# Reordering TensorE's full fp32 products around the score and context products of a cross-attention loop

## The chip, the cores and the metric

The kernel runs on all 8 cores of one Trainium2 chip. Each core takes one half (128 tokens) of one of four sequences and shares nothing with the others. The metric is the device time of the slowest core, in microseconds (us).

## What is computed

A decoder layer on x (4 x 256 x 256) with a context of 4 x 1601 x 256, in three blocks with a layer norm behind each: a gated linear attention, an attention block, a feed-forward block with quantised weights. The change touches only the second, which in the reference reads (cut):

```python
q  = _ln(_fp8_linear_pertensor(ln_out, wq, wq_scale, q_in_scale).reshape(b, s, g, hpg, d), qln_w, qln_b)
k  = _ln(_fp8_linear_pertensor(ln_out, wk, ...).reshape(b, s, g, d), kln_w, kln_b)
v  = _fp8_linear_pertensor(ln_out, wv, ...).reshape(b, s, g, d)
core = _gqa(q, k, v).reshape(b, s, nh * d)
qx = _ln(_fp8_linear_pertensor(ln_out, wqx, ...).reshape(b, s, g, hpg, d), qxln_w, qxln_b)
kx, vx = jnp.split(jnp.einsum('bsi,oi->bso', cond, w_kv_x), 2, axis=-1)
kx = _ln(kx.reshape(b, sc, g, d), kxln_w, kxln_b)
xout = _gqa(qx, kx, vx.reshape(b, sc, g, d)).reshape(b, s, nh * d)
cat = jnp.concatenate([core, xout], axis=-1)
return jnp.einsum('bsi,oi->bso', _div_clamp_fp8(cat, proj_smooth), wproj) * (proj_in_scale * proj_w_scale)
```

There are 8 groups g of 2 query heads, each with one key and value head of 128. `_gqa` is a softmax over 256 own tokens (self) and over 1601 context rows (cross).

## The kernel before

The attention block, attention_two, is one loop over the 8 groups, written out by hand for each engine: every engine has its own list of steps, tied by semaphores. It is software-pipelined. While group g is scored, group f = g + 1 is projected, and the last two value products of group g - 1 are still to be done. The flag project is true for g = 1 to 6, more for g up to 6.

The context has 13 tiles of 128 rows (the last 65), in four units of 4, 4, 4 and 1 tiles. TensorE's steps are:
- scores(g, n, i): cross scores of head n, half i of the context, six products of 400 columns. Each fp32 factor is split into a high and a low fp32r part, and `three` (L139 to L141) adds high x high, high x low and low x high. It waits for qk_lo (VectorE's low part of the queries) and for the split keys (XT), when n is 0.
- self_scores(g) (L1458): two products of unsplit, full fp32 factors. The trace shows two records for each full fp32 product. It waits for its bank and for the query and key copies (QK).
- cross_values(g, m) (L1516): full fp32 products of the exponentials (turned, pT) with the values vx, one for each of the tiles of unit m.
- self_values(g) (L1487): two full fp32 products with v_self.
- self_turned (L1479), probs_turned (L1500), x_turned (L1451), qk_turned (L1442): transposes.
- x_projected(f, m): the context's keys and values of unit m, by `three`; inputs(f): own queries, keys, values; projected(g): output weights.

All of them write PSUM slots handed out in the order of a list (`order`, kept as it is by the change): slots 0 to 2 have two banks, slot 3 holds OX (the cross output), slot 4 the small tiles in the order T(g - 1, 3), SS(g), SP(g), OS(g), PJ(g - 1), X(f, 3). A step waits until the slot's last user has been released by the engine that read it. So self_scores(g) waits until ScalarE's probs_copied(g - 1, 3) has copied T(g - 1, 3) out of slot 4.

ScalarE (`act`) copies turned exponentials to pT (probs_copied, L1049, two buffers by m % 2), takes exponentials (self_exp L1027, cross_exp L1034), copies own inputs (inputs_copied, L1003 to L1006, with v_self last), drains the context projections (x_drained, L973 to L975), and makes high parts (high_group L721, x_turned L1022). At the start of group g it copies T(g - 1, 3) and T(g - 1, 2). VectorE takes row maxima (L1231), normalises the context keys (x_normed, L1171, with roots rx that GpSimd makes, L899) and makes low parts (x_split L1177, qk_split L1217 and L1219). GpSimd also makes the low parts of the weights (L727).

TensorE's order at the head and in the middle of a group, before:

```python
scores(g, 0, 0); self_scores(g); scores(g, 0, 1); cross_values(g - 1, 2)
scores(g, 1, 0); cross_values(g - 1, 3); self_turned(g); scores(g, 1, 1)
...
probs_turned(g, 1); x_projected(f, 2); cross_values(g, 0); x_projected(f, 3); x_turned(f, 0)
```

(for g = 0, self_scores stands first and there are no value products; for g = 1, probs_turned(0, 2) and probs_turned(0, 3) stand ahead of it).

Of the kernel before, what the change touches and what calls it, by code (L numbers as in the profile page):

```python
# [6 lines left out]
ALU, ACT, AX = mybir.AluOpType, mybir.ActivationFunctionType, mybir.AxisListType  # L7
P = 128
# [3 lines left out]
TT = T // P  # L12
# [53 lines left out]
class Slots:  # L66
# [12 lines left out]
    def at(self, *use):  # L79
        return self.psum[self.place[use][0]]  # L80
# [649 lines left out]
def attention_two(nc, sem, x_res, x_own, c, w_q, wmean, had, wb, const, nm, dram):  # L730
# [5 lines left out]
    with ExitStack() as ctx:  # L736
        sb = lambda name, shape, dt=F32: ctx.enter_context(nc.sbuf_tensor(name, shape, dt))
# [2 lines left out]
        xq_own, xq_all = sb("xq_own", [P, 2, KD, P], F32R), sb("xq_all", [P, 2, KD, T], F32R)  # L740
        wp_raw, wp = sb("wp_raw", [P, 4, D]), pair("wp", [P, 4, D])
        qk_raw, qk_self, q_full, q = sb("qk_raw", [P, 6, P]), sb("qk_self", [P, 4 * P]), sb("q_full", [P, 2 * P]), pair("q", [P, 2 * P])
        vs = sb("v_self", [P, TT, P])
        kx_raw, kx_sq = sb("kx_raw", [P, CT, P]), [sb(f"kx_sq{i}", [P, UNIT, P]) for i in range(2)]
        kx = pair("kx", [P, CPAD])
        vx = [sb(f"vx{i}", [P, CT, P]) for i in range(2)]
# [1 line left out]
        sT, pT = sb("sT", [P, TT, 2 * P]), [sb(f"pT{i}", [P, UNIT, 2 * P]) for i in range(2)]  # L748
# [215 lines left out]
        def _(act):  # L964
# [29 lines left out]

            def first_values_copied():
                sl.wait_full(act, "V", 0)
                sl.release(act.activation(vs[:], at("V", 0)[:, 0, 0:TT * P].rearrange("p (t d) -> p t d", t=TT), ACT.Copy), "V", 0)

            def inputs_copied(f):
                sl.wait_full(act, "P", f)  # L1000
                ps = at("P", f)
                kv = ps[:, 1].rearrange("p (t j d) -> p t j d", t=TT, j=2)
                act.activation(qk_raw[:, 0:4].rearrange("p h d -> p (h d)"), ps[:, 0], ACT.Copy)  # L1003
                act.activation(qk_raw[:, 4:6], kv[:, :, 0], ACT.Copy).then_inc(s["qk_copied"], 1)
                sl.wait_full(act, "OS", f - 1)
                sl.release(act.activation(vs[:], kv[:, :, 1], ACT.Copy), "P", f)  # L1006

            def qk_turned(f):


                sl.wait_full(act, "QK", f)
                if f:
                    act.wait_ge(s["qk_lo"], f)
                ps = at("QK", f)
                act.activation(q_full[:], ps[:, 0, 2 * P:], ACT.Identity, bias=ln[:, 5:6], scale=ln[:, 4:5]).then_inc(s["qk_turned"], 1)
                act.activation(qk_self[:, 0:2 * P], ps[:, 0, 0:2 * P], ACT.Identity, bias=ln[:, 1:2], scale=ln[:, 0:1])
                sl.release(act.activation(qk_self[:, 2 * P:], ps[:, 1, 0:2 * P], ACT.Copy), "QK", f)

            def x_turned(f, i):
                k0, k1 = half_cols(i)  # L1020
                sl.wait_full(act, "XT", f, i)
                act.activation(kx[0][:, k0:k1], flat(at("XT", f, i))[:, 0:k1 - k0], ACT.Copy).then_inc(s["kx_hi"], 1)  # L1022
# [22 lines left out]
            def probs_copied(g, m):  # L1045

                n, r = unit_rows(m)
                sl.wait_full(act, "T", g, m)
                sl.release(act.activation(pT[m % 2][0:r, 0:n].rearrange("p t n -> p (t n)"), flat(at("T", g, m))[0:r, 0:n * 2 * P], ACT.Copy), "T", g, m)  # L1049
# [44 lines left out]

            for g in range(GROUPS):
                f, more, project = g + 1, g + 1 < GROUPS, 0 < g < GROUPS - 1
                if g:
                    probs_copied(g - 1, 3)
                    probs_copied(g - 1, 2)
                if FF_FIRST_SUM <= g <= FF_SUMMED:  # L1100
                    ternary_size(g - FF_FIRST_SUM)
                elif FF_FIRST_ROUND <= g < FF_FIRST_ROUND + FF_WEIGHTS:
                    ternary_rounded(g - FF_FIRST_ROUND)
                elif g == FF_FIRST_ROUND + FF_WEIGHTS:
                    ternary_clipped(FF_WEIGHTS - 1)
                self_exp(g)
                cross_exp(g, 0)
                sl.wait_full(act, "SP", g)
                sl.release(act.activation(flat(sT), at("SP", g)[:, 0], ACT.Copy), "SP", g)
                cross_exp(g, 1)  # L1110
                if more:
                    inputs_copied(f)
                if more and not project:
                    x_turned(f, 0)
                    x_turned(f, 1)
                elif f + 1 < GROUPS:
                    high_group(act, wb, f + 1, "own")
                self_out(g)
                if project:
                    x_drained(f, 0)  # L1120
                if not more:
                    break
                sums_copied(g)
                probs_copied(g, 0)
                output_weights(g)
                if project:
                    x_drained(f, 1)
                probs_copied(g, 1)
                if FF_FIRST_ROUND <= g < FF_FIRST_ROUND + FF_WEIGHTS - 1:
                    ternary_clipped(g - FF_FIRST_ROUND)  # L1130
                if project:
                    x_drained(f, 2)
                    x_drained(f, 3)

                if project and f + 1 < GROUPS:
                    high_group(act, wb, f + 1, "ctx")
                if project:
                    x_turned(f, 0)
                    qk_turned(f)
                    x_turned(f, 1)  # L1140
                elif more:
                    qk_turned(f)
                    high_group(act, wb, f + 1, "own")
                    high_group(act, wb, f + 1, "ctx")
# [235 lines left out]
        def _(pe):  # L1380
# [73 lines left out]
            def self_scores(f):  # L1454
                sl.wait_free(pe, "SS", f)
                sl.wait_out(pe, "QK", f)
                for n in range(HPG):
                    m = pe.matmul(at("SS", f)[:, 0, n * T:(n + 1) * T], qk_self[:, n * P:(n + 1) * P], qk_self[:, 2 * P:], start=True, stop=True)  # L1458
                sl.filled(m, "SS", f)
# [22 lines left out]
            def self_values(g):  # L1482
                sl.wait_free(pe, "OS", g)
                sl.wait_out(pe, "SP", g)
                sl.wait_out(pe, "P" if g else "V", g)
                for a in range(TT):
                    m = pe.matmul(at("OS", g)[:, 0, 0:2 * P], vs[:, a], sT[:, a], start=a == 0, stop=a == TT - 1)  # L1487
                sl.filled(m, "OS", g)

            def probs_turned(g, m):  # L1490
# [55 lines left out]
            for g in range(GROUPS):  # L1546
                f, more, project = g + 1, g + 1 < GROUPS, 0 < g < GROUPS - 1
                if g == 1:
                    probs_turned(0, 2)
                    probs_turned(0, 3)  # L1550
                if g == 0:
                    self_scores(g)
                scores(g, 0, 0)
                if g:
                    self_scores(g)
                scores(g, 0, 1)
                if g:
                    cross_values(g - 1, 2)
                scores(g, 1, 0)
                if g:  # L1560
                    cross_values(g - 1, 3)
                self_turned(g)
                scores(g, 1, 1)
                if more:
                    inputs(f)
                self_values(g)
                if project:
                    x_projected(f, 0)
                elif more:
                    x_turned(f, 0)  # L1570
                    x_turned(f, 1)
                if not more:
                    break
                if g:
                    projected(g - 1)
                sums_spread(g)
                probs_turned(g, 0)
                if project:
                    x_projected(f, 1)
                if g == FF_SUMMED:  # L1580
                    sl.wait_free(pe, "TOT")
                    pe.wait_ge(s["ff_abs"], 3)
                    sl.filled(pe.matmul(at("TOT")[:, 0, 0:3], const["ones"][:], wsum[:, 0:3], start=True, stop=True), "TOT")
                probs_turned(g, 1)
                if project:
                    x_projected(f, 2)
                cross_values(g, 0)
                if project:
                    x_projected(f, 3)
                if project:  # L1590
                    x_turned(f, 0)
                if more:
                    qk_turned(f)
                cross_values(g, 1)
                if project:
                    probs_turned(g, 2)
                    probs_turned(g, 3)
                    x_turned(f, 1)
# [296 lines left out]
```

## Time and profile before

| | us |
|---|---|
| median of 3 runs | 434.8 (433.32 to 435.08) |
| profiled execution, its own time | 434.38 |
| span of its slowest core (core 7) | 432.7 |
| spans of the 8 cores | 429.1 to 432.7 |
| TensorE busy with products, of the span | 377.5 |
| VectorE, ScalarE, GpSimd busy | 289.8, 251.5, 228.7 |
| mean granted clock of TensorE, by core | 0.952 to 0.961 |

The attention block's loop lies between 166 and 400 us of the span. Times below are from the start of core 7's span. In the timeline a row is one instruction, or a run of like ones (xN), with its start, its duration, and the engine's idle time before it. TensorE's records overlap, so the distance from one start to the next (the pitch) is what a record costs, not its duration.

### The profile page before, as it was taken

What the parts mean: (1) busy time and instruction counts of PE and PEld (TensorE: products, weight loads), DVE (VectorE), ACT (ScalarE), POOL (GpSimd) and SP (SyncE); (2) the same over time, 40 slices, a digit from 0 to 9 for tenths busy, and PEclk for the clock granted to TensorE, in tenths of its full rate; (3) what the DMA queues carried; (4) which work ended last, traced back from release to release, by engine and by line L of the source; (5) the groups of instructions that cost most, each with busy time, mean ns of one, the idle gap of its engine ahead of it and who ended that gap; (6) DMA issues with size and microseconds to landing.
All of it is one profiled execution on the core that took longest, in us unless ns stands there. A gap on an engine that the chain in (4) does not pass through costs nothing. (4 is left out here: it accounts for less than half of the span.)

```text
span 432.7 us, 6862 instructions; the slowest of 8 cores (429.1 to 432.7 us)
## 1 busy us (share of the span) xinstructions
PE 377.5 (87%) x2572; PEld 346.5 (80%) x2572; DVE 289.8 (67%) x586; ACT 251.5 (58%) x449; POOL 228.7 (53%) x225
## 2 busy tenths in 40 slices
PE   1998899998858787899999999999999999979392
PEld 1988788997857786789899899899899899968251
DVE  2175759767667887758768768669669665653554
ACT  3435364452413746777677687678868877684122
POOL 1444839462834425678738737737737733733030
PEclk9999999999868899999999999999999999999766
DMA  7740470801003122004106006001321301010000
GB/s 194 235 158 0 152 242 1 245 2 48 2 0 100 51 94 100 2 2 171 73 1 211 34 0 238 8 0 51 109 87 50 121 11 42 0 48 2 0 0 14
DMA packets 7376, 31.34 MB, mean 72 GB/s; under 512 B 2096, under 2 KB 2224, under 8 KB 5040
## 3 DMA queue, kind: packets, MB, share of 16 engines
q1 hardware_dynamic: 7344, 30.91, 21.3%
q8 instruction: 21, 0.34, 0.3%
q14 instruction: 11, 0.09, 0.1%
HBM read 30.77 MB, written 0.13 MB: 71 GB/s over the span
## 5 line engine op out<-in xcount | busy, mean ns | idle before, releaser
L139 PE MATMUL b_slot<-wb_hi,ctx_features_hi 128*128 128x256 f32 (+1 forms) x208 | 62.5, 301 | 1.1 <-PEq L156 1.1
L140 PE MATMUL b_slot<-wb_lo,ctx_features_hi 128*128 128x256 f32 (+1 forms) x208 | 59.1, 284 | 0.0
L141 PE MATMUL b_slot<-wb_hi,ctx_features_lo 128*128 128x256 f32 (+1 forms) x208 | 58.7, 282 | 0.0
L1516 PE MATMUL b_slot<-pT,vx 128*128 128x256 f32 (+1 forms) x208 | 50.0, 379 | 0.0
L727 POOL TENSOR_TENSOR wb_lo<-wb_raw,wb_hi 128x1536 fp32r<-128x1536 f32 (+1 forms) x16 | 39.3, 2464 | 19.0 <-ACT wb_hi L721 19.0
L1516 PEld LDWEIGHTS b_slot<-pT,vx 128*128 128x128 f32 (+1 forms) x208 | 38.1, 190 | 3.8
L1231 DVE TENSOR_REDUCE mxp<-b_slot 128x1 f32<-128x800 f32 (+1 forms) x32 | 31.0, 986 | 15.1 <-PE b_slot L141 14.9
L139 PEld LDWEIGHTS b_slot<-wb_hi,ctx_features_hi 128*128 128x128 f32 (+1 forms) x208 | 39.0, 188 | 1.6 <-issue 1.3
L1034 ACT ACTIVATE probs_cross<-b_slot,mxx 128x800 f32<-128x800 f32 (+1 forms) x32 | 29.4, 926 | 17.8 <-DVE mxx L1235 17.4
L140 PEld LDWEIGHTS b_slot<-wb_lo,ctx_features_hi 128*128 128x128 f32 (+1 forms) x208 | 38.9, 187 | 0.6
L141 PEld LDWEIGHTS b_slot<-wb_hi,ctx_features_lo 128*128 128x128 f32 (+1 forms) x208 | 39.0, 188 | 0.0
L973 ACT ACTIVATE kx_sq<-b_slot 128x512 f32<-128x512 f32 (+1 forms) x32 | 16.6, 518 | 34.0 <-PE b_slot L141 34.0
L899 POOL TENSOR_TENSOR rx<-ssq,neg_half 128x8 f32<-128x8 f32 (+1 forms) x16 | 23.4, 1464 | 24.2 <-DVE ssq L1157 23.7
L1171 DVE TENSOR_TENSOR kx_raw<-kx_raw,rx 128x1024 f32<-128x1024 f32 (+2 forms) x24 | 24.6, 1050 | 11.8 <-POOL rx L899 11.8
L1049 ACT ACTIVATE pT<-b_slot 128x1024 f32<-128x1024 f32 (+1 forms) x32 | 27.0, 866 | 6.2 <-PE b_slot L1500 6.1
L1500 PE MATMUL b_slot<-ident,probs_cross 128*128 128x128 f32 (+1 forms) x208 | 26.9, 273 | 3.9 <-ACT probs_cross L1034 2.5
L1500 PEld LDWEIGHTS b_slot<-ident,probs_cross 128*128 128x128 f32 (+1 forms) x208 | 24.0, 141 | 6.2 <-issue 2.8
L700 POOL TENSOR_SCALAR wb_raw<-wb_raw,head_scale 128x256 f32<-128x256 f32 (+1 forms) x64 | 27.9, 459 | 0.0
L274 POOL TENSOR_TENSOR w_vg_lo<-vg_raw,w_vg_hi 128x2048 fp32r<-128x2048 f32 x4 | 18.1, 4537 | 18.2 <-ACT w_vg_hi L318 18.2
L139 PE MATMUL b_slot<-kx_hi,q_hi 128*128 128x400 f32 x64 | 26.2, 410 | 0.0
L1177 DVE TENSOR_TENSOR kx_lo<-b_slot,kx_hi 128x1024 fp32r<-128x1024 f32 (+1 forms) x16 | 15.7, 989 | 13.1 <-ACT kx_hi L1022 13.1
L1022 ACT ACTIVATE kx_hi<-b_slot 128x1024 fp32r<-128x1024 f32 (+1 forms) x16 | 13.4, 844 | 18.6 <-PE b_slot L1451 18.6
(306 smaller groups left out, 1182.2 us busy)
## 6 DMA issues: line engine op xcount, KB each, us to landing
wb_raw<-dram_w_group SPq DMA_DIRECT2D x8, 1024.0 KB, 9.3
vg_raw<-dram_abc_vg SPq DMA_DIRECT2D x4, 1024.0 KB, 8.0
wp_raw<-dram_w_proj SPq DMA_DIRECT2D x8, 512.0 KB, 4.3
sqk_raw<-dram_abc_sqk SPq DMA_DIRECT2D x3, 768.0 KB, 5.6
wo_raw<-dram_abc_wo SPq DMA_DIRECT2D x4, 512.0 KB, 4.9
ff_raw<-dram_w_gate SPq DMA_DIRECT2D x2, 1024.0 KB, 6.4
ff_raw<-dram_w_up SPq DMA_DIRECT2D x2, 1024.0 KB, 7.1
ff_raw<-dram_w_down SPq DMA_DIRECT2D x2, 1024.0 KB, 6.6
```

Of the source, the lines that this page charges most:

```text
L139: pe.matmul(out, lh, rh, start=first, stop=False, **kw)
L140: pe.matmul(out, lh, rl, start=False, stop=False, **kw)
L141: return pe.matmul(out, ll, rh, start=False, stop=last, **kw)
L700: last = pool.tensor_scalar(heads, heads, wb["head_scale"][:, kd, j:j + 1], 1.0, ALU.mult, ALU.mult)
L727: pool.tensor_tensor(wb["w"][1][:, :, heads], wb["raw"][g % 2][:, :, heads], wb["w"][0][:, :, heads].bitcast(F32), ALU.subtract).then_inc( ...
L899: pool.tensor_tensor(rx[:, t0:t1], ssq[:, t0:t1], neg_half[:, 0:t1 - t0], ALU.pow).then_inc(s["x_rms"], 1)
L1034: sl.release(act.activation(probs_x[:, n, k0:k1], score_view(g, n, i), ACT.Exp, bias=mxx[:, n:n + 1], accum_out=smp[:, n, i:i + 1]), "C", ...
L1049: sl.release(act.activation(pT[m % 2][0:r, 0:n].rearrange("p t n -> p (t n)"), flat(at("T", g, m))[0:r, 0:n * 2 * P], ACT.Copy), "T", g, m)
L1171: last = dve.tensor_tensor(kx_raw[0:r, a:a + n], kx_raw[0:r, a:a + n], rx[0:r, a:a + n].unsqueeze(2).broadcast_to([r, n, P]), ALU.mult)
L1231: dve.tensor_reduce(mxp[:, n, i:i + 1], score_view(g, n, i), AX.X, ALU.max).then_inc(s["max_part"], 1)
L1500: last = pe.transpose(ps[0:r, (i * HPG + n) * P:(i * HPG + n + 1) * P], probs_x[:, n, t * P:t * P + r], ident[:])
L1516: last = pe.matmul(at("OX", g)[:, 0, 0:2 * P], vx[g % 2][0:r, t], pT[m % 2][0:r, i], start=t == 0, stop=t == CT - 1)
```

## The change

Four things change; the arithmetic and the PSUM list stay.
- TensorE: self_scores(g) stands ahead of scores(g, 0, 0) in every group. cross_values(g - 1, 3) follows cross_values(g - 1, 2) directly, ahead of scores(g, 1, 0). x_projected(f, 3) stands ahead of cross_values(g, 0).
- ScalarE: for g = 1 to 6 (project), T(g, 3) is copied between qk_turned(f) and x_turned(f, 1) of group g, not at the start of group g + 1. The copy of T(0, 3) stays at the start of group 1.
- v_self gets two buffers, by the parity of the group, and inputs_copied(f) no longer waits for self_values(f - 1).

```diff
--- before.py
+++ after.py
@@ -740,7 +740,7 @@
         xq_own, xq_all = sb("xq_own", [P, 2, KD, P], F32R), sb("xq_all", [P, 2, KD, T], F32R)
         wp_raw, wp = sb("wp_raw", [P, 4, D]), pair("wp", [P, 4, D])
         qk_raw, qk_self, q_full, q = sb("qk_raw", [P, 6, P]), sb("qk_self", [P, 4 * P]), sb("q_full", [P, 2 * P]), pair("q", [P, 2 * P])
-        vs = sb("v_self", [P, TT, P])
+        vs = [sb(f"v_self{i}", [P, TT, P]) for i in range(2)]
         kx_raw, kx_sq = sb("kx_raw", [P, CT, P]), [sb(f"kx_sq{i}", [P, UNIT, P]) for i in range(2)]
         kx = pair("kx", [P, CPAD])
         vx = [sb(f"vx{i}", [P, CT, P]) for i in range(2)]
@@ -994,7 +994,7 @@
 
             def first_values_copied():
                 sl.wait_full(act, "V", 0)
-                sl.release(act.activation(vs[:], at("V", 0)[:, 0, 0:TT * P].rearrange("p (t d) -> p t d", t=TT), ACT.Copy), "V", 0)
+                sl.release(act.activation(vs[0][:], at("V", 0)[:, 0, 0:TT * P].rearrange("p (t d) -> p t d", t=TT), ACT.Copy), "V", 0)
 
             def inputs_copied(f):
                 sl.wait_full(act, "P", f)
@@ -1002,8 +1002,7 @@
                 kv = ps[:, 1].rearrange("p (t j d) -> p t j d", t=TT, j=2)
                 act.activation(qk_raw[:, 0:4].rearrange("p h d -> p (h d)"), ps[:, 0], ACT.Copy)
                 act.activation(qk_raw[:, 4:6], kv[:, :, 0], ACT.Copy).then_inc(s["qk_copied"], 1)
-                sl.wait_full(act, "OS", f - 1)
-                sl.release(act.activation(vs[:], kv[:, :, 1], ACT.Copy), "P", f)
+                sl.release(act.activation(vs[f % 2][:], kv[:, :, 1], ACT.Copy), "P", f)
 
             def qk_turned(f):
 
@@ -1094,8 +1093,9 @@
 
             for g in range(GROUPS):
                 f, more, project = g + 1, g + 1 < GROUPS, 0 < g < GROUPS - 1
+                if g == 1:
+                    probs_copied(g - 1, 3)
                 if g:
-                    probs_copied(g - 1, 3)
                     probs_copied(g - 1, 2)
                 if FF_FIRST_SUM <= g <= FF_SUMMED:
                     ternary_size(g - FF_FIRST_SUM)
@@ -1137,6 +1137,7 @@
                 if project:
                     x_turned(f, 0)
                     qk_turned(f)
+                    probs_copied(g, 3)
                     x_turned(f, 1)
                 elif more:
                     qk_turned(f)
@@ -1484,7 +1485,7 @@
                 sl.wait_out(pe, "SP", g)
                 sl.wait_out(pe, "P" if g else "V", g)
                 for a in range(TT):
-                    m = pe.matmul(at("OS", g)[:, 0, 0:2 * P], vs[:, a], sT[:, a], start=a == 0, stop=a == TT - 1)
+                    m = pe.matmul(at("OS", g)[:, 0, 0:2 * P], vs[g % 2][:, a], sT[:, a], start=a == 0, stop=a == TT - 1)
                 sl.filled(m, "OS", g)
 
             def probs_turned(g, m):
@@ -1548,17 +1549,13 @@
                 if g == 1:
                     probs_turned(0, 2)
                     probs_turned(0, 3)
-                if g == 0:
-                    self_scores(g)
+                self_scores(g)
                 scores(g, 0, 0)
-                if g:
-                    self_scores(g)
                 scores(g, 0, 1)
                 if g:
                     cross_values(g - 1, 2)
+                    cross_values(g - 1, 3)
                 scores(g, 1, 0)
-                if g:
-                    cross_values(g - 1, 3)
                 self_turned(g)
                 scores(g, 1, 1)
                 if more:
@@ -1584,9 +1581,8 @@
                 probs_turned(g, 1)
                 if project:
                     x_projected(f, 2)
+                    x_projected(f, 3)
                 cross_values(g, 0)
-                if project:
-                    x_projected(f, 3)
                 if project:
                     x_turned(f, 0)
                 if more:
```

## Rows read from the trace of the kernel before

**Rows 1.** The page, part 1: busy us and share of the span, instructions

```profile
PE 377.5 (87%) x2572; PEld 346.5 (80%) x2572; DVE 289.8 (67%) x586; ACT 251.5 (58%) x449; POOL 228.7 (53%) x225
```

**Rows 2.** Stretches: length, busy PE, PEld, DVE, ACT, POOL, clock, DMA

```profile
282.17:313.75 31.58, 30.74 (x221) 29.15 (x219) 23.74 (x52) 25.10 (x46) 19.92 (x22) 1.00 0.16 56
```

**Rows 3.** Waits of PE: in total, times, longest

```profile
PE b_slot L1451 <- DVE kx_raw L1171: 5.9, 6, 1.9
```

**Rows 4.** Timeline of PE, group 2, around cross_values(g, 0): start, duration

```profile
243.87 1.89 PE L1516 MATMUL b_slot<-pT,vx 128*128 128x256 f32 x8
...
247.29 1.06 PE L1451 MATMUL b_slot<-ident,kx_raw 128*128 128x128 f32 x8 [0.83 <-DVE kx_raw L1171]
```

**Rows 5.** Timeline of DVE, ACT and POOL in the same group

```profile
228.81 0.99 DVE L1231 TENSOR_REDUCE mxp<-b_slot 128x1 f32<-128x801 f32 x1 [0.97 <-PE b_slot L141]
...
232.59 0.40 ACT L1006 ACTIVATE v_self<-b_slot 128x256 f32<-128x256 f32 x1
...
242.99 1.64 POOL L899 TENSOR_TENSOR rx<-ssq,neg_half 128x8 f32<-128x8 f32 x1
...
244.73 2.41 DVE L1171 TENSOR_TENSOR kx_raw<-kx_raw,rx 128x1024 f32<-128x1024 f32 x1 [1.82 <-POOL rx L899]
```

**Rows 6.** Timeline of PE, from group 2 into group 3

```profile
248.84 1.89 PE L1516 MATMUL b_slot<-pT,vx 128*128 128x256 f32 x8
250.57 1.25 PE L1500 MATMUL b_slot<-ident,probs_cross 128*128 128x128 f32 x10
251.66 0.66 PE L1451 MATMUL b_slot<-ident,kx_raw 128*128 128x128 f32 x5
...
253.38 1.08 PE L1458 MATMUL b_slot<-qk_self 128*128 128x256 f32 x4
...
255.40 1.89 PE L1516 MATMUL b_slot<-pT,vx 128*128 128x256 f32 x8
256.94 0.54 PE L139 MATMUL b_slot<-kx_hi,q_hi 128*128 128x400 f32 x1
257.31 0.34 PE L140 MATMUL b_slot<-kx_lo,q_hi 128*128 128x400 f32 x1
...
258.21 0.60 PE L1516 MATMUL b_slot<-pT,vx 65*128 65x256 f32 x2
...
260.17 0.28 PE L146 MATMUL b_slot<-wb_hi,xq_own 128*128 128x256 f32 x1
```

**Rows 7.** Timeline of ACT and DVE at the same time

```profile
252.36 0.66 ACT L1022 ACTIVATE kx_hi<-b_slot 128x577 fp32r<-128x577 f32 x1 [1.76 <-PE b_slot L1451]
252.91 1.28 ACT L1049 ACTIVATE pT<-b_slot 65x256 f32<-65x256 f32 x2
...
251.71 0.42 DVE L1219 TENSOR_TENSOR q_lo<-q_full,q_hi 128x256 fp32r<-128x256 f32 x1
253.05 0.76 DVE L1177 TENSOR_TENSOR kx_lo<-b_slot,kx_hi 128x577 fp32r<-128x577 f32 x1 [0.92 <-ACT kx_hi L1022]
```

**Rows 8.** Timeline of PE and ACT at the start of group 1

```profile
189.15 0.43 PE L139 MATMUL b_slot<-kx_hi,q_hi 128*128 128x400 f32 x1
...
190.31 1.02 PE L1458 MATMUL b_slot<-qk_self 128*128 128x256 f32 x4
...
189.68 1.28 ACT L1049 ACTIVATE pT<-b_slot 65x256 f32<-65x256 f32 x2
```

**Rows 9.** Timeline of PE from group 6 into group 7

```profile
375.88 1.25 PE L1500 MATMUL b_slot<-ident,probs_cross 128*128 128x128 f32 x10
377.12 0.69 PE L1451 MATMUL b_slot<-ident,kx_raw 128*128 128x128 f32 x5
...
378.96 1.02 PE L1458 MATMUL b_slot<-qk_self 128*128 128x256 f32 x4
```

**Rows 10.** Weight loads in 188 to 375 us, by form: count, busy, mean ns

```profile
L139 PEld LDWEIGHTS b_slot<-wb_hi,ctx_features_hi 128*128 128x128 f32 x144 | 27.1, 188 | 0.2
L1516 PEld LDWEIGHTS b_slot<-pT,vx 128*128 128x128 f32 x141 | 25.8, 190 | 2.7
```

## The prediction

> **What bounds the kernel now.** I read the busy shares first: TensorE's products fill 87% of the span, no other engine over 67% [rows 1]. Then the stretches by group: the steady groups (g = 2 to 6, five of them) repeat every 31.58 us, and in one of them TensorE is busy for 30.74 us at the full granted clock (1.00, the upper level, 2.4 GHz) [rows 2]. Then TensorE's waits: one recurs in the loop, 5.9 us in six times, x_turned(f, 0) (L1451) waiting for kx_raw of VectorE [rows 3]. So the loop is bound by TensorE's own stream plus one stall per group. On the timeline that stall is the 0.83 us ahead of x_turned at 247.29 [rows 4].
>
> What ends it matters for everything below. Backwards: x_turned(f, 0) starts at 247.29, VectorE's x_normed(f, 0) runs 244.73 to 247.14, it waits for GpSimd's roots (242.99, 1.64 us), and these stand in GpSimd's queue behind its split of the next weights, which waits for ScalarE's copy, which stands behind the exponentials of head 1, which wait for the row maximum of scores(g, 1, 1): VectorE starts that at 228.81, after an idle 0.97 us that TensorE ended [rows 5]. So from the end of scores(g, 1, 1) to x_turned(f, 0) some 18.5 us are set by the other engines' chain, and TensorE has 0.83 us to spare there. From x_turned(f, 0) on to the end of the next scores(1, 1) TensorE sets the pace. A microsecond saved in the second part shortens the loop; one saved in the first only lengthens the stall.
>
> **What a neighbour costs.** The change is about the order of two kinds of product: full fp32 ones (self_scores L1458, cross_values L1516, self_values) and the split fp32r ones (L139 to L141). Pure pitches first [rows 6]: eight records of cross_values followed by transposes take 250.57 - 248.84 = 1.73 us, 0.216 each; ten transposes take 1.09 us, 0.109 each. Where fp32r follows full fp32 the rows look costly: the eight from 255.40 to 256.94 show 0.19 each, and then the first fp32r record holds its place for 257.31 - 256.94 = 0.37 us. But these belong together, the last fp32 record is merely overlapped by the start of the next. From 255.40 to 258.21 there are eight fp32 and six fp32r records in 2.81 us; with 0.216 each, fp32r comes to 0.18. From 258.21 to 260.17 there are two fp32, four transposes and six fp32r records in 1.96 us: 0.432 + 0.436 + 6 x 0.182. The same pitch from two sequences with different borders, so a border costs nothing measurable (under 0.01 us). Around cross_values(g, 0), eight fp32 and six fp32r records of 256 columns stand ahead of x_turned. The profile has TensorE idle for the last 0.83 us, and such a record runs 0.28 us, so the last one starts at 247.29 - 0.83 - 0.28 = 246.18. From 243.87 that is 2.31 us for 8 x 0.216 and five pitches of 0.117, which is 0.182 x 256 / 400 [rows 4, 6]. No border cost there either.
>
> One stretch has an excess of its own: 251.66 to 253.38 is 1.72 us for five transposes (the last with 65 columns, 0.055) and six fp32r records, nominal 1.58, so +0.14; 253.38 to 255.40 is 2.02 us for four and six, nominal 1.96, so +0.06 [rows 6]. These are waits, not borders: scores(g, 0, 0) waits for q_lo, which VectorE finishes at 252.13, and self_scores waits for bank 4, which T(g - 1, 3) holds until ScalarE has copied it (start 252.91, 0.37 us) [rows 7].
>
> **The change, part by part.**
> *Self scores first (g = 1 to 7).* It removes the q_lo wait from the front: self_scores needs only the QK copies (ScalarE's work ahead of its idle 1.76 us, so done by 250.60) and bank 4. In its place the bank wait stands first, no longer covered by six fp32r records (1.09 us). In steady groups the change moves the copy of T(g, 3) to ScalarE's slot ahead of x_turned(f, 1), where ScalarE is idle for 1.76 us. The last of the ten transposes starts at 250.57 + 9 x 0.109 = 251.55. From the last transpose's start to the copy's start takes 0.26 us in the nearest pair (251.66 + 4 x 0.109 = 252.10 to kx_hi at 252.36) [rows 6, 7], so the copy starts at 251.81; from a copy's start to self_scores being under way takes 0.47 us plus the 0.06 excess, so 0.53 [rows 6, 7]: self_scores at 252.34. TensorE would be free at 251.66 + 0.49 = 252.15, a wait of 0.19 against 0.20 before. Steady groups: 5 x 0.00, with bounds of -0.20 (the copy is as early as TensorE) and +0.20 (the release takes as long again) per group. The copy of T(g, 3) ends by about 252.2, before kx_hi is due at 252.36, so VectorE's x_split(f, 1), ended 253.81, is in time for scores(g, 0, 1) at 254.3; if that 0.5 us cover went, the rest would be paid once per group.
>
> *The first group of the loop (g = 1).* Here nothing moves the copy: after group 0 ScalarE splits weights first and reaches T(0, 3) at 189.68, while TensorE is ready at 189.15 [rows 8]. Before, scores(1, 0, 0) ran in that gap and self_scores at 190.31 waited for nothing. Now: self_scores at 189.68 + 0.53 = 190.21, scores(1, 0, 1) at 190.21 + 0.86 + 1.09 = 192.16, against 190.31 + 0.86 = 191.17 before. Cost +0.99. It lies ahead of scores(1, 1, 1), so the chain carries it on in full. Bounds 0 (absorbed) and 1.1.
>
> *Entering the last group (g = 7).* The transposes at 377.12 and six fp32r records take 1.84 us against 1.58 nominal, 0.26 waited for q_lo; the ten transposes ahead take 1.24, of which 0.15 is a wait [rows 9]. T(6, 3) is now copied from 376.86 + 0.26 = 377.12, self_scores at 377.65, TensorE free at 377.61; scores(7, 0, 1) then at 377.65 + 1.95 = 379.60 against 378.96 + 0.86 = 379.82. Gain 0.22, bounds 0 and 0.26.
>
> *Both late value products together.* cross_values(g - 1, 3), 2 records, 0.43 us, moves ahead of scores(g, 1, 0). Borders cost nothing, so the work ahead of scores(g, 1, 1) is the same. scores(g, 1, 0) ends 0.43 us later; its row maximum (0.99 us on VectorE) then ends 0.5 us ahead of the end of scores(g, 1, 1), as self_turned and six records (1.5 us) stand between. VectorE was idle 0.97 us there [rows 5], so that cover shrinks to 0.5; were it gone, each group would pay the rest. self_turned needs GpSimd's normalised exponentials at the same moment as before, and they come earlier, since self_scores does. Cost 0.
>
> *Last context unit ahead of the first value product.* The same records between the same two points, ahead of the stall that x_normed(f, 0) ends, which covers 0.83 us: cost and gain 0. Slot 4, which X(f, 3) wants 1.7 us earlier, is free once VectorE has added PJ(g - 1); should that be late, the stall covers 0.83 us of it. X(f, 3) is drained 1.7 us earlier, while ScalarE idles; VectorE reads it only after x_normed(f, 0). 0.
>
> *The second v_self buffer* takes the wait for self_values out of inputs_copied. Its copy at 232.59 has no idle time ahead of it [rows 5], so nothing waited: 0. The change moves no DMA, and the queues of SP and GpSimd keep their order.
>
> **A rule against the rows.** The rows give 190 ns for a weight load of full fp32 and 188 ns for fp32r [rows 10], and both hide under the running product. The Trainium skill (TensorE: Matmul & The Clock Gate, Weight-path perf modes) says that fast weight load is off for fp32 input and on for others. By that rule a full fp32 load would be the slower one and stick out most behind a short fp32r product, so grouping would pay: an estimate from rows of 0.19 - 0.12 = 0.07 us for each of the two removed entries, 7 x 0.14 = 1.0 us in all, and the sum below would be 434.6. The equal loads speak against it in this case.
>
> **Sum.** +0.99 (g = 1), 5 x 0.00, -0.22 (g = 7): +0.8 us. The profiled execution took 434.4 us (span 432.7, 1.7 around it), the median of three runs is 434.8. The sum goes on the median: 435.6 us, and on the profiled one 435.2.
>
> **The rivals.**
> 1. *Borders do cost.* Then the 0.19 us by which a first fp32r record stands out (0.37 against 0.18) is a real loss after transposes and fp32 alike. The change removes two such exits, one at the head of each group (7 x 0.19 = 1.3 us) and one behind cross_values(g, 0), which counts only in group 6 where no stall absorbs it (0.19): 435.6 - 1.5 = 434.1; were the other five real too, 433.1. As a cost of entering full fp32 behind a short record instead (0.19 - 0.12 us, two entries a group), it gives 434.6. For: the first-record rows. Against: the sums above. None is 0.5% under 434.8. Chance 0.12.
> 2. *The g = 1 wait is absorbed.* If ScalarE reaches T(0, 3) earlier, or the chain after scores(1, 1, 1) has slack, 434.8 - 0.2 = 434.6. Against: the chain starts with an idle VectorE [rows 5]. Chance 0.15.
> 3. *Slower.* The bank handed from ScalarE to TensorE now stands at the head of each group with nothing queued ahead; if it takes longer than my two latencies, everything behind it (all scores) is late. It decides at (2.2 - 0.8) / 6 = 0.23 us per group above my 0.19: self_scores 0.42 us after the transposes end. With 0.3: 434.8 + 0.8 + 1.8 = 437.4. For: handovers of 0.26 and 0.53 are single readings. Against: the same bank costs 0.06 us now, and the two readings leave little room. Chance 0.10.
> 4. *The chain itself shortens*, because self maxima and exponentials come earlier and free ScalarE and GpSimd: it would take the 0.83 us stall out of five groups, 4.2 us, 431.4. Against: the chain starts with the last scores, whatever came before. Chance 0.05.
> The forecast has 0.58.
>
> **Chances and range.** A measurement of this kernel tells about 0.5% (2.2 us) from no change. Faster: rival 4 and a little of 1, 0.07. Slower: rival 3 and the upper end of the steady bound, 0.11. Same: 0.82. The range runs from rival 1 with nothing absorbed (433.1) to rival 3 (437.4).
>
> **What would show it.** In the trace after: self_scores at g = 1 starts some 1.0 us after the transposes end, idle put down to ScalarE's pT copy; in steady groups some 0.2 us; the period from self_scores to self_scores stays 31.5 to 31.6 us; the wait of L1451 for kx_raw stays near 5.9 us; fourteen records of cross_values and fp32r still take nominal time. I am wrong if the period falls by more than 0.15 us, or if that wait shrinks.

## The result, and the profile after

The changed kernel takes 435.55 us (median of 15 runs); the kernel before, over 15 runs, 434.18 us (433.32 to 435.36). Fourteen of the changed kernel's runs lie between 434.39 and 438.04 us; the fifteenth took 455.0 us in the chip's slower state (cores 4 to 7 took 445 to 453 us at a lower clock) and is left out of the ratio. The ratio is 1.0039, with a 95% interval of 1.0023 to 1.0056: the mean is 1.7 us longer, 1.0 to 2.4 (the medians differ by 1.4). That is clear of zero; 0.39% is below the 0.5% that the prediction called no change, and the upper end of the interval just above it.

Forecast were 435.6 us and +0.8 us from the 434.8 of the first three runs; against the median of 15 the same +0.8 would have been 435.0. That 435.6 meets 435.55 so closely is therefore luck in part: the three runs' median was 0.6 us too high, and the step forecast was 0.6 us smaller than the 1.4 between the medians.

The profiled execution took 437.51 us, its slowest core is core 3. The page of that core, the busy shares and the granted clock in 40 slices:

```profile
PE 380.1 (87%) x2572; PEld 348.7 (80%) x2572; DVE 291.0 (67%) x586; ACT 251.3 (58%) x449; POOL 227.9 (52%) x225
...
PEclk9999999999859899999999999999999999998566
```

TensorE's busy share is the 87% of [rows 1] again; the count of instructions is the same. Its waits (total us, times, longest):

```profile
PE b_slot L1452 <- DVE kx_raw L1172: 5.9, 6, 1.9
...
PE b_slot L1459 <- ACT pT L1048: 0.7, 1, 0.7
```

The first line is that of [rows 3], to the tenth of a microsecond: the stall ahead of x_turned, which the prediction called outside TensorE's reach, has not moved. (In the changed kernel the lines behind the new buffer stand one further on TensorE's side, so L1452 is the L1451 of before and L1517 the L1516; on ScalarE's, where a wait went, the copies to pT are L1048 for L1049.) The second line is new. It is the wait for bank 4 (the prediction's name for slot 4 of the list), and the 0.7 us stand in one place.

### The profile page after: what moved, and what is told of

It reads as the page before. It is cut to its first block and busy times, and to the rows that moved or that the text cites. A ratio compares the mean times of both kernels' runs of the same rounds, so it can differ in the third digit from the quotient of the medians.

```text
span 435.8 us, 6862 instructions; the slowest of 8 cores (429.4 to 435.8 us)
## 1 busy us (share of the span) xinstructions
PE 380.1 (87%) x2572; PEld 348.7 (80%) x2572; DVE 291.0 (67%) x586; ACT 251.3 (58%) x449; POOL 227.9 (52%) x225
## 3 DMA queue, kind: packets, MB, share of 16 engines
HBM read 30.77 MB, written 0.13 MB: 71 GB/s over the span
## 5 line engine op out<-in xcount | busy, mean ns | idle before, releaser
L139 PE MATMUL b_slot<-wb_hi,ctx_features_hi 128*128 128x256 f32 (+1 forms) x208 | 61.4, 295 | 1.1 <-PEq L156 1.1
L1517 PE MATMUL b_slot<-pT,vx 128*128 128x256 f32 (+1 forms) x208 | 48.9, 379 | 0.0
L1517 PEld LDWEIGHTS b_slot<-pT,vx 128*128 128x128 f32 (+1 forms) x208 | 38.4, 191 | 4.1
L1048 ACT ACTIVATE pT<-b_slot 128x1024 f32<-128x1024 f32 (+1 forms) x32 | 27.7, 870 | 14.7 <-PE b_slot L1501 14.7
L1501 PE MATMUL b_slot<-ident,probs_cross 128*128 128x128 f32 (+1 forms) x208 | 27.9, 279 | 3.9 <-ACT probs_cross L1033 2.5
L1164 DVE TENSOR_REDUCE ssq<-kx_sq 128x4 f32<-128x512 f32 (+1 forms) x32 | 17.9, 576 | 8.1 <-ACT kx_sq L973 8.1
```

The costliest lines, as they stand in the source:

```text
L139: pe.matmul(out, lh, rh, start=first, stop=False, **kw)
L1501: last = pe.transpose(ps[0:r, (i * HPG + n) * P:(i * HPG + n + 1) * P], probs_x[:, n, t * P:t * P + r], ident[:])
L1517: last = pe.matmul(at("OX", g)[:, 0, 0:2 * P], vx[g % 2][0:r, t], pT[m % 2][0:r, i], start=t == 0, stop=t == CT - 1)
```

## Where the time went: the two traces side by side

No kernel besides these two was run on the chip. So what follows compares two profiled executions, eight cores each; a size read from them is a measurement, a cause that no run switched on or off is argued. The section on experiments says which runs would settle what stays open.

**The whole loop.** A good ruler is self_turned, which stands right ahead of scores(g, 1, 1) in every group of both kernels. Its records, all 32, with the first and the last start. Before, core 7:

```profile
L1479 PE MATMUL b_slot<-ident,probs_self x32: 270/272/301, 172.0 to 384.5; 128*128 128x128 f32 x32
```

After, cores 2 and 3:

```profile
L1480 PE MATMUL b_slot<-ident,probs_self x32: 271/272/303, 167.5 to 381.4; 128*128 128x128 f32 x32
...
L1480 PE MATMUL b_slot<-ident,probs_self x32: 271/272/299, 171.8 to 385.6; 128*128 128x128 f32 x32
```

From the first to the last record: 212.5 us before, 213.9 and 213.8 after. On the other cores it is 212.5 to 212.6 before and 213.7 to 213.9 after. So the seven passages from group 0 to group 7 cost about 1.2 us more on each of the eight cores, where the sum said 0.8. By passage, the same core before and after: the first costs 0.97 to 1.02 us more, each of the next five 0.05 to 0.07 on average, and the last 0.03 to 0.06 less. These add up to 0.99 + 0.3 - 0.05 = 1.24 us.

**The first group.** TensorE after the change, from the last transposes of group 0 to self_turned of group 1 and of group 2:

```profile
187.95 1.25 PE L1501 MATMUL b_slot<-ident,probs_cross 128*128 128x128 f32 x10
189.91 1.13 PE L1459 MATMUL b_slot<-qk_self 128*128 128x256 f32 x4 [0.71 <-ACT pT L1048]
190.69 0.53 PE L139 MATMUL b_slot<-kx_hi,q_hi 128*128 128x400 f32 x1
...
196.32 0.60 PE L1480 MATMUL b_slot<-ident,probs_self 128*128 128x128 f32 x4
...
227.96 0.60 PE L1480 MATMUL b_slot<-ident,probs_self 128*128 128x128 f32 x4
```

ScalarE at the same time:

```profile
189.49 1.28 ACT L1048 ACTIVATE pT<-b_slot 65x256 f32<-65x256 f32 x2
```

And the same marks before:

```profile
188.13 1.25 PE L1500 MATMUL b_slot<-ident,probs_cross 128*128 128x128 f32 x10
...
190.99 0.53 PE L139 MATMUL b_slot<-kx_hi,q_hi 128*128 128x400 f32 x1
...
195.51 0.60 PE L1479 MATMUL b_slot<-ident,probs_self 128*128 128x128 f32 x4
...
227.08 0.60 PE L1479 MATMUL b_slot<-ident,probs_self 128*128 128x128 f32 x4
```

Ten transposes from 187.95 last until 187.95 + 1.09 = 189.04. Self_scores is recorded at 189.91, and the profile names the releaser: pT of ScalarE. It really gets going a little later: four records take 190.69 - 189.91 = 0.78 us up to the first fp32r record, where they take 0.68 at an unhindered place (190.99 - 190.31 before, [rows 8] and the second row below), so 0.10 of the wait is hidden in the first record. ScalarE starts the copy at 189.49, 0.45 us after TensorE is ready. By the same reckoning it was 0.46 us before the change (188.13 + 1.09 = 189.22 to 189.68 [rows 8]): the copy is as late as it was, and only now does TensorE wait for it. From the transposes to self_turned it is 196.32 - 187.95 = 8.37 us, before 195.51 - 188.13 = 7.38: +0.99. The prediction had +0.99.

**The steady groups.** From self_turned(1) to self_turned(2): 227.96 - 196.32 = 31.64 us, before 227.08 - 195.51 = 31.57. Over the five steady groups and the eight cores it is 0.05 to 0.07 us more per group, where the prediction had 0.00. TensorE in the passage from group 2 to group 3, where [rows 6] lie:

```profile
248.17 1.07 PE L1452 MATMUL b_slot<-ident,kx_raw 128*128 128x128 f32 x8 [0.83 <-DVE kx_raw L1172]
...
251.46 1.26 PE L1501 MATMUL b_slot<-ident,probs_cross 128*128 128x128 f32 x10
252.55 0.66 PE L1452 MATMUL b_slot<-ident,kx_raw 128*128 128x128 f32 x5
253.18 1.13 PE L1459 MATMUL b_slot<-qk_self 128*128 128x256 f32 x4
253.96 0.53 PE L139 MATMUL b_slot<-kx_hi,q_hi 128*128 128x400 f32 x1
254.33 0.34 PE L140 MATMUL b_slot<-kx_lo,q_hi 128*128 128x400 f32 x1
...
256.34 2.32 PE L1517 MATMUL b_slot<-pT,vx 128*128 128x256 f32 x10
258.31 0.53 PE L139 MATMUL b_slot<-kx_hi,q_hi 128*128 128x400 f32 x1
...
259.58 0.60 PE L1480 MATMUL b_slot<-ident,probs_self 128*128 128x128 f32 x4
```

ScalarE there, with the copy of T(2, 3) (65 partitions) now ahead of kx_hi:

```profile
252.75 0.38 ACT L1048 ACTIVATE pT<-b_slot 65x256 f32<-65x256 f32 x1 [1.27 <-PE b_slot L1501]
253.24 0.65 ACT L1021 ACTIVATE kx_hi<-b_slot 128x577 fp32r<-128x577 f32 x1
```

The last of the ten transposes starts at 251.46 + 9 x 0.109 = 252.44. The copy starts at 252.75, 0.31 us later; the prediction took 0.26, from a handover whose last transpose has 65 columns, not 128. The five transposes from 252.55 leave TensorE free at 252.55 + 0.49 = 253.04. Self_scores is recorded at 253.18 and again holds its first record 0.10 us too long (253.96 - 253.18 = 0.78), so it is under way at 253.28: 0.53 us after the copy's start, as predicted, and 0.24 us after the transposes, against 0.19 predicted and 0.20 before. The difference of 0.05 us is the handover, 0.25 us over five groups. The kernel before had already shown it, where the transposes ahead of a copy to pT all have 128 columns:

```profile
236.44 1.04 PE L1500 MATMUL b_slot<-ident,probs_cross 128*128 128x128 f32 x8
...
237.51 1.03 ACT L1049 ACTIVATE pT<-b_slot 128x1024 f32<-128x1024 f32 x1 [0.41 <-PE b_slot L1500]
```

The last transpose starts at 236.44 + 7 x 0.109 = 237.20 and the copy 0.31 us later. This pair, and not the one with 65 columns, was the one to take. (That the width of the last transpose makes the difference is a reading of these pairs; no run varied it.) In the changed kernel kx_hi follows at 253.24, 0.49 us behind the copy; it would have been due at 253.25 (0.26 us behind the last transpose of x_turned, 252.99), so it isn't delayed.

**Borders between full fp32 and fp32r.** Again a first fp32r record seems to cost 0.37 us behind full fp32 (253.96 to 254.33). But count a whole stretch. From cross_values at 256.34 to self_turned at 259.58 there are ten fp32 records and six fp32r ones, with one return from fp32 to fp32r: 10 x 0.216 + 6 x 0.182 = 3.25 us by their pitches, and 3.24 measured. Before, the same sixteen records stood in another order (eight, six, two), from 255.40 [rows 6] to self_turned:

```profile
258.64 0.60 PE L1479 MATMUL b_slot<-ident,probs_self 128*128 128x128 f32 x4
```

258.64 - 255.40 = 3.24 us, the same. This pair alone isn't a test of borders, though. The transposes of self_turned run at the pitch of full fp32 too (0.109 us for 128 columns, 0.216 for 256), so the entry into full fp32 behind the last score product has only moved, from cross_values to self_turned. The place to look is group 6, where no stall follows cross_values(6, 0). The passage from probs_turned(6, 1) to x_turned(7, 0) holds the same records in both kernels. Before, cross_values stands in the middle of the context records, with a return to fp32r behind it and an entry into the transposes of x_turned behind the last of them. After, it stands behind them all, directly ahead of the transposes: one return and one entry fewer. Before:

```profile
366.48 1.03 PE L1500 MATMUL b_slot<-ident,probs_cross 128*128 128x128 f32 x8
...
370.19 1.89 PE L1516 MATMUL b_slot<-pT,vx 128*128 128x256 f32 x8
...
372.62 1.04 PE L1451 MATMUL b_slot<-ident,kx_raw 128*128 128x128 f32 x8
```

After:

```profile
367.58 1.03 PE L1501 MATMUL b_slot<-ident,probs_cross 128*128 128x128 f32 x8
...
372.00 1.89 PE L1517 MATMUL b_slot<-pT,vx 128*128 128x256 f32 x8
373.72 1.04 PE L1452 MATMUL b_slot<-ident,kx_raw 128*128 128x128 f32 x8
```

372.62 - 366.48 = 6.14 us, and 373.72 - 367.58 = 6.14 us. A return of 0.19 us would have shown. This passage is the closest thing to an experiment that the pair of traces holds, and it speaks against the idea behind the change: here and in the sixteen records above, the two kinds add up by their own pitches, 0.216, 0.18 and 0.117. An entry into cross_values behind fp32r records of 256 columns stands in both kernels: from 366.48 to 370.19 it is 3.71 us for eight transposes (0.87) and 24 records of 0.117 (2.81), so 0.03 us at most are left for it.

**The stall and its chain.** VectorE in the same passage, the row maximum of scores(2, 1, 1), and q_lo:

```profile
229.69 0.99 DVE L1232 TENSOR_REDUCE mxp<-b_slot 128x1 f32<-128x801 f32 x1 [0.54 <-PE b_slot L141]
...
252.59 0.43 DVE L1220 TENSOR_TENSOR q_lo<-q_full,q_hi 128x256 fp32r<-128x256 f32 x1
```

From the row maximum to x_turned(3, 0) it is 248.17 - 229.69 = 18.48 us, before 247.29 - 228.81 = 18.48 [rows 4, 5]. TensorE is idle for 0.83 us ahead of x_turned in both, though the records ahead of it now stand in another order. VectorE's idle time ahead of that row maximum fell from 0.97 to 0.54 us, as the prediction had it (cover of 0.5 left), since scores(g, 1, 0) ends later. q_lo is ready at 252.59 + 0.43 = 253.02, and scores(g, 0, 0), now behind self_scores, no longer waits for it.

**The last group.** TensorE and ScalarE:

```profile
376.98 1.26 PE L1501 MATMUL b_slot<-ident,probs_cross 128*128 128x128 f32 x10
378.34 0.69 PE L1452 MATMUL b_slot<-ident,kx_raw 128*128 128x128 f32 x5
378.87 1.08 PE L1459 MATMUL b_slot<-qk_self 128*128 128x256 f32 x4
...
378.27 0.38 ACT L1048 ACTIVATE pT<-b_slot 65x256 f32<-65x256 f32 x1 [1.27 <-PE b_slot L1501]
```

The copy starts at 378.27, 0.31 us behind the last transpose (376.98 + 9 x 0.109 = 377.96) once more. Self_scores starts at 378.87, and TensorE would have been free at 378.34 + 0.49 = 378.83. The 0.04 us between them have the predicted size, but by the 0.53 us of the steady groups the bank was free at 378.80 already, so it isn't shown that they are a wait for the bank. And one thing was not foreseen: from the ten transposes to x_turned(7, 1) it is now 378.34 - 376.98 = 1.36 us, 0.27 more than nominal, where it was 0.15 more before [rows 9]. x_turned(7, 1) needs x_normed(7, 1), and starts 0.15 us behind its end in both kernels. VectorE, after, and then before:

```profile
376.99 1.20 DVE L1172 TENSOR_TENSOR kx_raw<-kx_raw,rx 128x512 f32<-128x512 f32 x2
```

```profile
375.89 1.08 DVE L1171 TENSOR_TENSOR kx_raw<-kx_raw,rx 128x512 f32<-128x512 f32 x2
```

Its two products take 1.20 us instead of 1.08, and so on all eight cores. Why they became longer the traces don't show. So of the 0.22 us that the prediction gained here, 0.12 were lost one step earlier, and 0.05 remain in the passage from self_turned of group 6 to that of group 7. Before, and then after:

```profile
353.40 0.60 PE L1479 MATMUL b_slot<-ident,probs_self 128*128 128x128 f32 x4
...
384.17 0.60 PE L1479 MATMUL b_slot<-ident,probs_self 128*128 128x128 f32 x4
```

```profile
354.51 0.60 PE L1480 MATMUL b_slot<-ident,probs_self 128*128 128x128 f32 x4
...
385.23 0.60 PE L1480 MATMUL b_slot<-ident,probs_self 128*128 128x128 f32 x4
```

384.17 - 353.40 = 30.77 us, and 385.23 - 354.51 = 30.72.

**The tail.** Behind the loop nothing was changed. Yet the slowest cores differ there too. Two stretches of 10 us, from 0.7 us ahead of self_values of group 7, before (core 7) and after (core 3); columns as in [rows 2]:

```profile
385.00:395.00 10.00, 7.22 (x47) 6.21 (x46) 4.54 (x15) 5.50 (x11) 2.65 (x3) 1.00 0.16 54
395.00:405.00 10.00, 6.41 (x36) 5.28 (x35) 4.22 (x13) 2.55 (x4) 2.65 (x2) 1.00 0.00 0
```

```profile
386.00:396.00 10.00, 7.30 (x36) 6.09 (x35) 4.96 (x16) 5.34 (x10) 2.51 (x3) 0.83 0.16 54
396.00:406.00 10.00, 7.89 (x46) 6.80 (x44) 2.76 (x9) 2.39 (x3) 2.35 (x1) 0.94 0.00 0
```

The granted clock is 1.00 in the first stretch before and 0.83 after, which means a part of it at the lower level (1.2 GHz). In it TensorE waits 2.5 us for the exponentials of the last head, after as before, with short products around. From self_values of group 7 (385.70 and 386.77) to the end of the span it is 47.0 us before and 49.0 after: 2.0 us more for the same work. But this isn't a mark of the changed kernel. Two cores of the execution after it:

```profile
core 2: 429.4 us, clock 0.960
core 3: 435.8 us, clock 0.949
```

Core 2 goes from its last self_turned record (381.4) to its end (429.4) in 48.0 us, core 3 in 50.2 (385.6 to 435.8); before, core 7 took 48.2 and core 3 of that execution 49.9. A short and a long tail occur in both kernels. After, five cores have 50.1 to 50.3 and three 48.0 to 48.2; before, one has 49.9, three 49.3 and four 48.1 to 48.7. What goes with it is the clock between 5 and 10 us behind that last record. After, core 2 (short) and core 3 (long):

```profile
386.40:391.40 5.00, 4.69 (x34) 4.09 (x32) 3.08 (x12) 2.46 (x4) 1.34 (x2) 1.00 0.02 3
```

```profile
390.60:395.60 5.00, 4.76 (x23) 4.03 (x22) 3.07 (x12) 2.44 (x4) 1.33 (x2) 0.66 0.02 3
```

On the sixteen cores of the two executions the division is clean: the six with a tail of 48.0 to 48.2 us have 1.00 there, the ten with 48.7 to 50.3 have 0.66 to 0.71. All sixteen wait the same 2.5 us for the exponentials, so that wait alone doesn't decide which level a core gets. Whether the 1.2 us of shift in the loop makes the lower clock in the tail likelier, or this is chance between two executions, one profile of each can't tell.

The account, over the eight cores of the two profiled executions: the mean span went from 431.0 to 432.3 us, +1.3. The loop gives +1.2, on each core to 0.1 us. The tail (span less last start of self_turned) has a mean of 49.4 us against 48.9, +0.5, and the part ahead of the loop (first start of self_turned) 169.1 against 169.6, -0.5. That part's code is the same in both kernels, and on the single cores it runs from 167.4 to 172.0 before and 167.5 to 171.8 after, so half a microsecond in its mean is what two executions differ by anyway, and the tail's half may be the same. Nor is this one execution typical: over the fourteen runs of the ratio the changed kernel's mean span is 431.3 us, and the profiled one has the longest, 432.3. The interval of the ratio, 1.0 to 2.4 us, holds the loop's 1.2, so nothing beyond the loop is needed to explain the result; whether the tail adds to it stays open.

## Experiments

None was run, so no theory was tested by switching a cause on or off, and the four parts of the change were only measured together. What the pair of traces gives instead is told above: the same records in two orders (borders), the first group (bank 4 copied late), and the unmoved stall (chain of the other engines). Four edits would test the account; they weren't tried on the chip, and no figure below is a measurement of one.

Self scores of group 1 alone put back behind scores(1, 0, 0). If the account is right, the passage from self_turned(0) to self_turned(1) falls by 0.99 us, and nothing else moves:

```diff
-                self_scores(g)
+                if g != 1:
+                    self_scores(g)
                 scores(g, 0, 0)
+                if g == 1:
+                    self_scores(g)
```

Self scores second in all groups from 1, with the rest of the change kept: the period should be 31.53 to 31.58 us, since the early copy of T(g, 3) takes away the 0.06 us wait of [rows 6], and the value products side by side are worth nothing.

The four tiles of cross_values(g - 1, 2) set singly between score products, in the kernel before: three returns from fp32 to fp32r more per group (four in place of one). Free borders leave the period at 31.58 us; a border of 0.19 us would add 7 x 3 x 0.19 = 4.0 us in all.

GpSimd's roots for the context keys one step earlier, in the kernel before. This is the edit that the chain points to, as the stall is the longest time that TensorE stands still in a steady group:

```diff
                     qk_roots(f)
-                    qk_centred(f)
                     x_roots(f, 0)
+                    qk_centred(f)
                     qk_normed(f)
```

qk_centred takes 1.48 us on GpSimd right ahead of x_roots (241.41 to 242.89). But x_roots also needs VectorE's x_eps (L1157), which starts at 241.71 and ends with qk_centred. Before, group 2, and the same step in group 6, where GpSimd waits beside it:

```profile
241.71 1.20 DVE L1157 TENSOR_SCALAR ssq<-ssq 128x8 f32<-128x8 f32 x1
...
368.03 0.17 DVE L1157 TENSOR_SCALAR ssq<-ssq 128x8 f32<-128x8 f32 x1
```

The same eight columns take 1.20 us beside qk_centred and 0.17 beside an idle GpSimd. If x_eps is short with qk_centred out of its way, the roots could start about 1 us earlier, more than the 0.83 us of the stall. That is an estimate from these two rows.

## Why the prediction came out as it did

- *What bounds the kernel.* Held. The period is TensorE's stream plus one stall, and the stall is still 0.83 us and 5.9 us in all.
- *A neighbour costs nothing.* Held for the return to fp32r, by the 6.14 us of group 6 with a return fewer and no shorter, and by the sixteen records that take what their pitches add up to. Rival 1 in its first form (434.1 or 433.1) falls with it.
- *The rule on fast weight load* that the prediction took from the Trainium skill (TensorE: Matmul & The Clock Gate, Weight-path perf modes). The prediction's price for it was wrong: 0.19 - 0.12 us takes the pitch of fp32r records with 256 columns, but both entries that the change removes, into self_scores and into cross_values(g - 1, 3), stand behind score records of 0.18 us. That is 0.01 us each and 0.1 in all, not 1.0, and too little to see here. Where cross_values does follow 256-column records, at most 0.03 us are left for it, not 0.07. So the 434.6 us of this form fall, and the rule itself wasn't put to the test.
- *The first group pays.* Held: 0.99 us predicted and 0.99 measured up to self_turned, 0.97 to 1.02 over the passage on the eight cores. Rival 2 (absorbed) falls: the steady groups gave none of it back.
- *Steady groups neutral.* This is the term that was mis-sized. The step that failed is "from the last transpose's start to the copy's start takes 0.26 us in the nearest pair": it is 0.31. Five groups at 0.05 to 0.07 us are 0.3 us that the sum lacked. It lies within the bound of +0.20 per group, so the range held it, and rival 3, which needed 0.23 more per group, didn't come about. The period of 31.64 us is just outside the 31.5 to 31.6 that the prediction named as its sign.
- *Entering the last group.* Mis-sized too: a gain of 0.22 us was forecast and 0.05 measured. Of the difference 0.12 were lost in a longer x_normed(7, 1), which the prediction held constant. The 0.04 us ahead of self_scores have the size forecast, but not clearly its reason.
- *Value products, context unit, second v_self buffer: 0.* None was measured alone. The waits and the longer x_normed explain the loop's 1.2 us to within 0.1, so little is left for them; the 18.48 us of the chain, unchanged, are where the context unit's 0 can be seen. VectorE's cover fell to 0.54 us as said.
- *Rival 4 (the chain shortens).* It fell: 18.48 us in both. Early self maxima and exponentials give the chain nothing, since it starts behind the last scores.
- *The tail* was left out altogether, that is, put at nothing without a reason. It runs from 48.0 to 50.3 us for the same work, together with the clock's level there, and the metric takes the slowest of eight cores. Whether the change moved it isn't shown.

The sum should have been +1.2 us for the loop; it said +0.8. The sign and the place were right, and the size was two thirds of the loop's part and about half of the measured 1.7 us. The two terms that were off, +0.3 in the steady groups and +0.17 at the last, both made the sum too small.

## What to carry to other kernels

Don't read the cost of a switch between kinds of product from the first record behind it: count a stretch with the same records in two orders, or with two mixes, and solve for the pitches. When a step is moved to the head of a pipeline stage, list what it waits for and who releases it in the first stage as well, where the releaser's own list is often longer: here one group of eight paid 0.99 of 1.2 us. A handover between engines is read from the pair most like it, in the width of the last product too: 0.05 us was lost five times by taking the nearest one. And a gain on an engine counts only in the part of the loop between the end of the other engines' chain and its start.

## What was not expected of the hardware

A wait doesn't always show as a gap. In the first group the profile names 0.71 us of idle time, but the first self_scores record also holds its place 0.10 us longer than its pitch (0.78 against 0.68 us for four), and so it does in steady groups. The execution after also had tails of two lengths for the same work, 48.0 and 50.2 us on cores of one chip in one execution. Ahead of the part that differs, all cores have the same wait of 2.5 us; six of sixteen then keep the upper clock level for the next products and ten don't (1.00 against 0.66 to 0.71 over 5 us). Half a per cent of the kernel hangs on that, more than on all that the change did in the loop.
